# An attention block on eight cores: order of the projections, of the transfers and of the max units

**Profile.** One profiled execution on the slowest core, in us unless ns is written; L12 is line 12 of the kernel. 1 busy time (PEld: TensorE's weight loads), 2 busy tenths in 40 slices (PEclk: granted clock), 3 DMA queues, 4 the chain that ended last, 5 costly groups with the idle time before them and its releaser, 6 DMA issues.

```text
span 170.3 us, 3550 instructions; the slowest of 8 cores (164.8 to 170.3 us)
## 1 busy us (share of the span) xinstructions
PE 147.1 (86%) x1328; PEld 97.7 (57%) x1328; DVE 110.8 (65%) x295; ACT 79.6 (47%) x152; POOL 45.8 (27%) x110
## 2 busy tenths in 40 slices
PE   0479989999999999895899929999998899998743
PEld 0369768886576775662455515555665675665321
DVE  3797874674969679576879926889982330045351
ACT  3228796741133251216448306475668665483310
POOL 4475909700030302000222301223223530222000
PEclk9999999999999999999789975999999999999985
DMA  6798864659752541542454774000000000000003
GB/s 146 226 308 283 248 178 123 194 119 272 208 149 67 136 78 18 159 119 75 126 61 58 183 220 171 4 2 4 0 4 2 4 2 4 0 4 0 0 0 123
DMA packets 15928, 17.35 MB, mean 102 GB/s; under 512 B 2656, under 2 KB 12384, under 8 KB 15656
## 3 DMA queue, kind: packets, MB, share of 16 engines
q1 hardware_dynamic: 15912, 17.14, 37.7%
HBM read 7.93 MB, written 0.52 MB: 50 GB/s over the span
## 4 chain that ended last, share of the span: by engine, by line
PE 64%; DVE 17%; ACT 9%; DMA 4%; POOL 2%; issue 2%; SPq 0%; DVEq 0%; ACTq 0%; POOLq 0%
PE banks L961 11%; PE banks L1063 10%; PE banks L1016 10%; PE banks L1048 8%; PE banks L1020 8%; DVE junk L755 5%; PE banks L1071 4%; PE banks L1023 3%; DMA qs<-mt 3%; DVE rest L801 2%; DVE mx L758 2%; ACT split L565 2%; PE banks L922 2%; ACT pt L649 2%; DMA ks<-in_x 2%
## 5 line engine op out<-in xcount | busy, mean ns | idle before, releaser
L649 ACT ACTIVATE pt<-banks 128x512 f32<-128x512 f32 (+3 forms) x72 | 41.2, 599 | 29.7 <-PE banks L1048 29.0
L755 DVE CUSTOM_DVE_ANT_0 junk<-banks,strip 128x512 bf16<-128x512 f32 x64 | 42.6, 685 | 5.3 <-PE banks L961 5.1
L961 PE MATMUL banks<-ks,qs 96*128 96x512 bf16 x96 | 37.4, 407 | 3.2 <-DVE mx L755 2.3
L524 POOL TENSOR_SCALAR_AFFINE_SELECT pt<-pt 32x128 f32<-32x128 f32 x64 | 19.6, 309 | 67.7 <-ACT pt L649 67.0
L1048 PE MATMUL banks<-qs,ks 106*128 106x128 bf16 (+7 forms) x288 | 28.7, 226 | 4.4 <-DMA qs<-mt 3.3
L1048 PEld LDWEIGHTS banks<-qs,ks 106*128 106x128 bf16 x288 | 21.5, 101 | 16.1 <-issue 5.4
L758 DVE TENSOR_REDUCE mx<-banks 128x1 f32<-128x512 f32 x32 | 22.0, 687 | 5.9 <-PE banks L961 5.8
L1063 PE MATMUL banks<-pt,vg 128*32 128x128 f32 (+7 forms) x576 | 24.4, 288 | 0.6 <-POOL pt L524 0.6
L961 PEld LDWEIGHTS banks<-ks,qs 96*128 96x128 bf16 x96 | 9.3, 100 | 18.9 <-DVE mx L755 9.2
L495 POOL TENSOR_TENSOR w_lo<-ks,w_hi 128x512 fp32r<-128x512 f32 x8 | 10.3, 1285 | 30.0 <-ACT w_hi L549 30.0
L1063 PEld LDWEIGHTS banks<-pt,vg 128*32 128x32 f32 x576 | 13.3, 112 | 7.6 <-issue 2.6
(11 more groups left out here) (95 smaller groups left out, 186.0 us busy)
## 6 DMA issues: line engine op xcount, KB each, us to landing
ks<-split SPq DMA_DIRECT2D x48, 128.0 KB, 2.4
ks<-in_x SPq DMA_DIRECT2D x8, 256.0 KB, 6.2
qs<-split SPq DMA_DIRECT2D x24, 64.0 KB, 2.0
ks<-in_wk SPq DMA_DIRECT2D x4, 256.0 KB, 6.7
ks<-in_wq SPq DMA_DIRECT2D x4, 256.0 KB, 5.6
ks<-in_wv SPq DMA_DIRECT2D x1, 1024.0 KB, 9.7
wo_sb<-in_wo SPq DMA_DIRECT2D x1, 1024.0 KB, 6.8
ks<-k_rows SPq DMA_DIRECT2D x4, 160.0 KB
```

Of the source, the lines that this page charges most:

```text
L524: pool.affine_select(out=blk, in_=blk, compare_op=ALU.is_ge, fill=0.0, base=0, pattern=[[0, HG], [1, OWN]], channel_multiplier=-1).then_in ...
L649: act.activation(dst, src, ACT.Exp, scale=Q_SCALE).then_inc(s_exp, 1)
L755: dve.tensor_tensor_reduce(junk[:, AT[x] % RING, :], ring_bank(x), strip[:, :], 1.0, LOW, ALU.add, ALU.max, dst).then_inc(s_emptied, 1)
L961: pe.matmul(bank, qs[0:TERMS, t, j, i * P:(i + 1) * P], ks(t)[0:TERMS, j, c * CH:(c + 1) * CH], start=True, stop=True).then_inc(s_filled, 1)
```

**Timings so far.**

| what | before |
| --- | --- |
| median of 3 runs | 171.79 us (170.42 to 172.0) |
| span of the profiled execution, slowest core | 170.3 us (cores 164.8 to 170.3) |
| TensorE busy | 147.1 us (86%) |
| VectorE busy | 110.8 us (65%) |
| ScalarE busy | 79.6 us (47%) |
| GpSimd busy | 45.8 us (27%) |
| mean granted TensorE clock of that core | 0.953 |
| chain that ended last | TensorE 64%, VectorE 17%, ScalarE 9%, DMA 4% |

**Computes.**

```python
x = x + attention(layernorm(x), Wq, bq, Wk, bk, Wv, bv, Wo, bo)   # x: (2, 1024, 512), 32 heads of 16, causal
x = x + experts(layernorm(x), router_w, router_b, A, Bm)          # 8 experts of rank 16, top 2

# attention
q, k, v = x @ Wq.T + bq, x @ Wk.T + bk, x @ Wv.T + bv             # each split into 32 heads
scores = einsum('bhqd,bhkd->bhqk', q, k) / sqrt(16)
att = softmax(where(causal, scores, -inf))
out = einsum('bhqk,bhkd->bhqd', att, v) @ Wo.T + bo
```

**Patch.** The projections come in another order, with the value projections of tiles 0 and 1 as one interleaved pair at the start, and Wv is loaded in four pieces between the tiles of x. The four stacks become one tensor, are filled one after the other, and the mask rows of rounds 1 to 3 are copied by one pair of transfers; the max rows of round 1 are loaded right behind them. The first two parts of every q are moved by transfers that ScalarE issues. Of the max units of rounds 1, 2 and 3, now 19, 12 and 6 are done ahead of the round before, where it was 16 in each; the ring has 44 items among the projections.

```diff
-PROJ = [("k", 0, 0), ("k", 1, 0), ("k", 2, 0), ("k", 0, 1), ("q", 0, 0), ("k", 2, 1), ("k", 1, 1),
-        ("v", 0, 0), ("v", 1, 0), ("v", 2, 0), ("v", 3, 0), ("q", 1, 0), ("v", 4, 0), ("q", 2, 0),
-        ("k", 3, 0), ("v", 5, 0), ("v", 6, 0), ("q", 3, 0), ("v", 7, 0), ("k", 3, 1)]
+PROJ = [("v", 0, 0), ("v", 1, 0), ("k", 0, 0), ("v", 2, 0), ("v", 3, 0), ("k", 0, 1), ("q", 0, 0),
+        ("k", 1, 0), ("v", 4, 0), ("k", 1, 1), ("q", 1, 0), ("v", 5, 0), ("k", 2, 0), ("k", 2, 1),
+        ("v", 6, 0), ("q", 2, 0), ("k", 3, 0), ("q", 3, 0), ("k", 3, 1), ("v", 7, 0)]
 NPROJ
...
-TILES_AT = {(0, 0): (0, 1), (0, 4): (2,), (0, 8): (3,), (0, 16): (4,), (1, 2): (5,), (1, 11): (6,), (2, 9): (7,)}
+TILES_AT = {(2, 0): (3,), (3, 0): (4,), (3, 6): (5,), (4, 0): (6,), (4, 6): (7,)}
...
-PIECES = [("k", 0), ("k", 1), ("k", 2), ("q", 0), ("q", 1), ("q", 2), ("k", 3), ("q", 3)]
-PLACES = (0, 1, 2, 3, 0, 3, 2, 1)
+PIECES = [("k", 0), ("q", 0), ("k", 1), ("q", 1), ("k", 2), ("q", 2), ("k", 3), ("q", 3)]
+PLACES = (0, 1, 2, 3, 0, 1, 2, 3)
...
-CUT_AFTER = {2: [("wv", 0), ("wv", 1)], 3: [("w", 4)], 4: [("wv", 2), ("wv", 3)], 10: [("w", 5)], 12: [("w", 6)],
-             15: [("w", 7)]}
+CUT_AFTER = {8: (4,), 11: (5, 6), 14: (7,)}
...
-LAST_UNITS = TT - 1
-EARLY = 16
+LAST_UNITS = TT + 3
+EARLY = (NU, 19, 12, 6)
...
-ROOMS = {9: 6, 10: 6, 11: 2, 12: 5, 13: 3, 14: 2, 15: 2, 16: 6, 17: 1, 18: 6, 19: 3}
+ROOMS = {9: 3, 10: 1, 11: 6, 12: 4, 13: 4, 14: 7, 15: 1, 16: 4, 17: 1, 18: 4, 19: 9}
...
-        items = [("max unit", t + 1, v) for v in range(EARLY, NU)]
+        items = [("max unit", t + 1, v) for v in range(EARLY[t + 1], NU)]
...
-            items += [("max rows", t + 1)] + [("max unit", t + 2, v) for v in range(2, EARLY)]
+            items += [("max rows", t + 1)] + [("max unit", t + 2, v) for v in range(2, EARLY[t + 2])]
...
+        def stack_free(queue, t):
+            if t == 2:
+                queue.wait_ge(s_xh, len(DVE_NORMS))
+                queue.wait_ge(s_xh_late, len(ACT_NORMS))
+            if t == 3:
+                queue.wait_ge(s_whi, len(PIECES))
+                queue.wait_ge(s_wlo, len(PIECES))
+                queue.wait_ge(s_vhi, KC)
+                queue.wait_ge(s_vlo, KC)
+        def move_part(queue, n, part):
+            kind, t, c = PROJ[CUTS[n]]
+            b = n % SB
+            for term in range(NTERMS):
+                if kind == "k" and K_PART[term] == part:
+                    queue.dma_start(ks(t)[term:TERMS:NTERMS, :, c * CH:(c + 1) * CH], split[:, b, part, :]).then_inc(s_moved[b], 16)
+                if kind == "q" and Q_PART[term] == part:
+                    queue.dma_start(qs[term:TERMS:NTERMS, t, :, :], split[:, b, part, 0:NQ]).then_inc(s_moved[b], 16)
...
             load_x(0)
             load_x(1)
+            load_wv(0)
+            load_wv(1)
             load_x(2)
+            load_wv(2)
+            load_wv(3)
+            load_x(3)
             load_weight(0)
-            load_x(3)
             load_x(4)
+            sp.dma_start(bias_qk[:, 0, :], bq).then_inc(s_bias, 16)
+            sp.dma_start(bias_qk[:, 1, :], bk).then_inc(s_bias, 16)
             load_x(5)
-            load_weight(1)
             load_x(6)
             load_x(7)
+            load_weight(1)
             load_weight(2)
             load_weight(3)
-            sp.dma_start(bias_qk[:, 0, :], bq).then_inc(s_bias, 16)
-            sp.dma_start(bias_qk[:, 1, :], bk).then_inc(s_bias, 16)
-            sp.dma_start(wv_stage[:, :, :], wv).then_inc(s_wv, 16)
...
-            def mask_rows(t):
-                sp.dma_start(ks(t)[MASK_ROW:ROWS], k_rows[:, :].unsqueeze(1).to_broadcast([TT + MROWS, HT, L])).then_inc(s_rows[t], 16)
-                sp.dma_start(qs[MASK_ROW:MAX_ROW, t, :, :],
-                             q_rows[:, :].unsqueeze(1).to_broadcast([TT, HT, NQ])).then_inc(s_rows[t], 16)
+            def mask_rows(t0, t1):
+                k_all = stacks[MASK_ROW:ROWS, t0:t1, :, :].rearrange("p t j l -> p (t j) l")
+                q_all = qs[MASK_ROW:MAX_ROW, t0:t1, :, :].rearrange("p t j n -> p (t j) n")
+                sp.dma_start(k_all, k_rows[:, :].unsqueeze(1).to_broadcast([TT + MROWS, (t1 - t0) * HT, L])).then_inc(s_rows[t0], 16)
+                sp.dma_start(q_all, q_rows[:, :].unsqueeze(1).to_broadcast([TT, (t1 - t0) * HT, NQ])).then_inc(s_rows[t0], 16)
             def move_parts(n):
-                kind, t, c = PROJ[CUTS[n]]
-                if t == 2:
-                    sp.wait_ge(s_xh, len(DVE_NORMS))
-                    sp.wait_ge(s_xh_late, len(ACT_NORMS))
-                if t == 3:
-                    sp.wait_ge(s_whi, len(PIECES))
-                    sp.wait_ge(s_wlo, len(PIECES))
-                    sp.wait_ge(s_vhi, KC)
-                    sp.wait_ge(s_vlo, KC)
-                b = n % SB
-                of = K_PART if kind == "k" else Q_PART
-                for part, ready in enumerate((s_q1, s_q2, s_q3)):
-                    sp.wait_ge(ready, n + 1)
-                    for term in range(NTERMS):
-                        if of[term] == part and kind == "k":
-                            sp.dma_start(ks(t)[term:TERMS:NTERMS, :, c * CH:(c + 1) * CH], split[:, b, part, :]).then_inc(s_moved[b], 16)
-                        elif of[term] == part:
-                            sp.dma_start(qs[term:TERMS:NTERMS, t, :, :], split[:, b, part, 0:NQ]).then_inc(s_moved[b], 16)
+                kind, t, _ = PROJ[CUTS[n]]
+                stack_free(sp, t)
+                if kind == "k":
+                    sp.wait_ge(s_q1, n + 1)
+                    move_part(sp, n, 0)
+                    sp.wait_ge(s_q2, n + 1)
+                    move_part(sp, n, 1)
+                sp.wait_ge(s_q3, n + 1)
+                move_part(sp, n, 2)
+            move_parts(0)
             load_weight(4)
-            move_parts(0)
-            move_parts(1)
-            move_parts(3)
-            move_parts(4)
             load_weight(5)
+            for n in range(1, 4):
+                move_parts(n)
             load_weight(6)
-            move_parts(2)
-            move_parts(6)
-            move_parts(5)
-            move_parts(7)
+            for n in range(4, 6):
+                move_parts(n)
             load_weight(7)
-            move_parts(8)
             sp.wait_ge(s_pool, POOL_CONSTS - 2)
             sp.wait_ge(s_masks, 2)
-            mask_rows(0)
+            mask_rows(0, 1)
+            for n in range(6, 8):
+                move_parts(n)
             load_max_rows(sp, 0)
-            for n in range(9, NSPLIT):
+            for n in range(8, NSPLIT):
                 move_parts(n)
-            for t in range(1, NT):
-                mask_rows(t)
+            mask_rows(1, NT)
+            load_max_rows(sp, 1)
...
-            load_max_rows(sp, 1)
...
-            for i in range(3):
-                inverse_deviation(i, i + 1)
-            weight_low(0)
+            pool.memset(vg[:, :, 0:H, HD], 1.0).then_inc(s_pool, 1)
+            pool.memset(vg[:, :, H, :], 1.0).then_inc(s_pool, 1)
+            inverse_deviation(0, 1)
+            inverse_deviation(1, 2)
+            wv_low(0)
+            inverse_deviation(2, 3)
+            wv_low(1)
+            wv_low(2)
             inverse_deviation(3, 4)
+            wv_low(3)
             inverse_deviation(4, 5)
             inverse_deviation(5, 6)
-            weight_low(1)
+            weight_low(0)
             inverse_deviation(6, 7)
-            weight_low(2)
             inverse_deviation(7, 8)
-            weight_low(3)
-            pool.memset(vg[:, :, 0:H, HD], 1.0).then_inc(s_pool, 1)
-            pool.memset(vg[:, :, H, :], 1.0).then_inc(s_pool, 1)
-            for u in CUT_AFTER:
-                for what, n in CUT_AFTER[u]:
-                    (weight_low if what == "w" else wv_low)(n)
+            for n in range(1, STAGE):
+                weight_low(n)
+            for n in range(STAGE, len(PIECES)):
+                weight_low(n)
...
+            def move_q(u):
+                n = CUTS.index(u)
+                stack_free(act, PROJ[u][1])
+                act.wait_ge(s_q1, n + 1)
+                move_part(act, n, 0)
+                act.wait_ge(s_q2, n + 1)
+                move_part(act, n, 1)
+            wv_high(0)
             xT_high(0)
+            xT_high(1)
+            wv_high(1)
+            wv_high(2)
+            wv_high(3)
             weight_high(0)
-            xT_high(1)
             xT_high(2)
             xT_high(3)
             normalise_x(4)
+            act.wait_ge(s_pool, POOL_CONSTS)
+            copy_v(0)
+            copy_v(1)
+            normalise_x(5)
+            xT_high(4)
+            part_1(2)
+            xT_high(5)
+            normalise_x(6)
+            part_2(2)
+            normalise_x(7)
+            copy_v(3)
+            xT_high(6)
+            xT_high(7)
             weight_high(1)
-            normalise_x(5)
             weight_high(2)
+            copy_v(4)
             weight_high(3)
```

(156 more changed lines are left out.)

**Effect.** Run time went up by 1.3%.

| what | before | after |
| --- | --- | --- |
| median | 171.39 us (4 runs) | 173.47 us (173.34 to 174.09, 4 runs) |
| ratio to before | | 1.0126, 95% interval 1.0085 to 1.0167 |
| span of the profiled execution, slowest core | 170.3 us | 171.3 us (cores 167.5 to 171.3) |

The change made the kernel 1.3% slower; 167.0 us was forecast. The median of before differs from the one shown further up, as one more run was taken beside the changed kernel.

What follows compares the result with a forecast made beforehand. TensorE's work was taken to bound the projections, with a 3.3 us wait for max rows before round 1. Sum: 171.8 - 3.3 - 1 - 1.5 + 1 = 167.0 us, 8 times in 10 within 163.5 to 171.0.

Steps and rivals of the forecast that it cites:

- Step (a): Start of round 1: max rows issued before the late weights' loads, near 90 us; 3.3 us saved plus about 1 us clock loss.
- Step (b): Start of the projections: values of tiles 0 and 1 first, five full projections done near 27.6 us; 1.5 us gained.
- Step (c): Max units: round 0 loses 7, round 2 gains 10, 3 more among the projections, where VectorE is full; 1 us lost.
- Step (d): Projections: ScalarE issues 20 transfers but is under half busy there; nothing on the path, no time counted.
- The other side: Projections: units behind the last, VectorE's load and ScalarE's issues stall TensorE, 5 us lost, clock falls; 173.5 us, chance 0.13.

**Why the prediction was wrong.**

**The main cause.** The kernel got slower for two reasons. ScalarE has to start every cut (the splitting of a k or q result into three parts), and it is held by the five transfers that it now issues behind every q; and starting with the values makes the beginning later. Together these cost more than the early max rows bring. The size: the old projections with the early max rows and nearly the same late units took 0.982 of before; the change took 1.013. It differs from that mainly in the order of the projections, the start and ScalarE's transfers (and in three more units among the projections and one copy of mask rows for three rounds), so these cost about 3.1%, 5.3 us of 171.4. Up to the start of round 1 that is 3.3 us in the median of the eight cores (96.6 to 99.9 us) and 5.0 in the slowest (96.9 to 101.9).

The start accounts for 1.4 us of it in the median core and 3.2 in the slowest (first unit at 41.6 and 43.6 us, with 40.2 and 40.4 before). The rest lies between the first max unit and round 1, which took 58.4 us where that other kernel took 56.3. ScalarE's issues cost 3.0 us there: with GpSimd issuing the same transfers it was 55.4 us, so without them the new order would have been 0.9 us faster in this stretch, not 2.1 slower.

This was shown by the stages and not by the whole time: with GpSimd issuing, the ratio, 1.0095, had an interval of 0.999 to 1.020, because that run's first unit came 2.3 us later than the changed kernel's, for a reason that lay ahead of the first of these transfers. In the two of its cores where the first unit came at 41.5 and 42.2 us, round 1 began at 97.2 and 97.8 us, earlier than in any core of the changed kernel (98.5 to 101.9). And in the old order of the projections ScalarE's issues cost 2.0 us of that stretch, but nothing that could be told in the whole time (0.998, 0.990 to 1.006).

**Step (a), the wait for the max rows of round 1 goes, 4.3 us gained: held.** With that order of the queue alone the kernel took 168.8 us, 0.978 of before, 3.8 us less. The clock's part was real too: in four of the eight cores of the kernel before, the granted clock fell to half at the start of round 1, and that round took 18.4 to 19.3 us there against 17.1 in the others; with the early rows it did not fall there in any core and the round took 17.1 to 17.4. In the changed kernel the rows were issued 0.2 us behind their copy, where it had been 6.6 us, but at 94.0 us and not near 90, as the later projections had pushed the copy back to 93.8.

**Step (b), the start, 1.5 us gained: wrong, and of the wrong sign.** It said that five full projections would be done near 27.6 us; the fifth ended at 30.6 us in the median core and 32.7 in the slowest. VectorE was taken to be as busy as before there; in fact it stood idle for 20.8 us before the first unit, where it had been 13.0. The chain of the changed kernel at the start, in its slowest core (start, length, what), shows what it overlooked:

```profile
1.72 7.13 DMA ks<-in_wv
8.87 0.63 ACT wv_hi L564
9.50 0.49 ACT xT_hi L551
10.02 0.69 DVE xT_lo L726
...
12.16 5.50 PE banks L1051 x13
```

ScalarE takes the first piece of Wv ahead of the first transposed tile, the piece landed 7.1 us behind its issue, and all of VectorE's ordered work stood behind ScalarE. TensorE then spent 5.5 us on 13 matmuls, 0.42 us each, with the clock shown as granted in full, where in the kernel before, at 29 us, 24 took 5.49. How long this half rate lasts goes with how late the core is. The fastest core of the changed kernel (first fence below) was at full rate from 12.5 us on and had its first unit at 40.6 us; the slowest (second fence) still ran two matmuls at half rate at 16.2 us and had it at 43.6:

```profile
12.45 0.62 PE L1051 MATMUL banks<-wv_hi,xT_hi 128*128 128x512 f32 x2
```

```profile
16.16 1.03 PE L1051 MATMUL banks<-wv_hi,xT_hi 128*128 128x512 f32 x2
```

With the values first, the cuts start 7 us later in the median core (the first at 24.0 us, with 17.2 before), so four instead of seven of twelve lie ahead of the first unit, and VectorE's work between it and round 0 grows by 9 us.

**Step (c), units and VectorE's load, 1 us lost: the mechanism was there, its size was not read from the stages.** Step (c) counted three more units, some 2 us; VectorE's work ahead of round 0 grew by 9.0 us, as three cuts came behind the first unit too. Moving three units out of the last projection changed nothing in the time (1.0108), moving ten into round 2 nothing either (0.9818 with, 0.9777 without). Taking some 3.6 us of cuts off VectorE shortened the time from the first unit to round 1 by 1.8 us, though it left the ratio at 1.0107, with a first unit 0.7 us later. So this load is a part of the loss, smaller than what it adds to VectorE's work. The units moved into round 2 made it 2.7 us longer and rounds 0 and 1 only 1.2 and 1.9 us shorter, and a spell of half clock turned up at the start of round 3, which costs up to 1.6 us to the end (37.1 and 35.5 us in two cores with and without it). Ahead of it stood a pause that the late units made: in the 4 us before round 3 TensorE was busy 2.5 us, where it had been 3.6. This was not counted.

**Step (d), ScalarE's transfers, "nothing on the path": with (b), this is the step that failed.** It put the 20 issues at nothing, and they cost 3.0 us between the first max unit and round 1. It argued from a share: ScalarE was under half busy. ScalarE works in order, and is not free because it is idle on average: five issues of 0.62 us stood as one block of 3.1 us ahead of the next cut, the share of ScalarE's issuing in the chain was 5%, 8.6 us, and the time from the first unit to round 0 fell by 4 us wherever these issues went, to SyncE's queue or to GpSimd (of which round 0 gave 1.2 back in the latter case). The Trainium skill, in "DMA: Bandwidth & Descriptors", section "Issuing engines are not separate DMA queues", says that issuing from several engines saves only the issuing time, "which is usually small relative to the DMA itself". By the first half the trace agrees: on ScalarE's queue they landed after 2.5 us, on SyncE's after 2.0 before. The second half does not carry over here: six issues in a row took 3.7 us while each transfer landed 2.0 us after its issue, and the queue of issues was the scarce thing. With all parts on SyncE's queue the changed kernel took 1.039 of before, because the first unit and then the mask rows came late, and the max rows of round 1, issued right behind these, landed 7 to 10 us after their issue.

**The other side,** slower at 173.5 us by VectorE's load, ScalarE's issues and a falling clock, named what happened, but was given 0.13, because each part of it was weighed by itself and by busy shares. That its figure was met within 0.1 us is in part luck. It had 5 us lost in the projections; from the first unit to round 0 they lost 6.7 and ahead of it 1.4. It had the gains as forecast; round 0 alone gave 8.0. The clock fell in the projections (0.96 from the first unit to round 0, with 1.00 before), but not over the kernel: the mean of the slowest core was 0.968, with 0.953 before.

**What stays open.** The two pieces, 1.4 and 2.1 us, add up to 3.5 in the median core where 3.3 are to be explained, as medians of single stages do not add up exactly. Round 1 itself took 16.3 us where it was 15.5 in the old order with the same late units; no run says why. The merged mask-row transfers were not tried alone, nor was the start, so which part of it costs what (the values first, or Wv in four pieces) is argued from the chain. Why TensorE reaches its full rate between 12 and 17 us, according to the core, was not settled; waits for Wv and x from memory fit, but were only argued. A kernel with the early max rows and q's transfers on GpSimd, in the old order, was not tried.

**What to carry to other kernels.**

Before giving an engine transfers to issue, look at what stands right behind them in its order, and price the block of issues (here 5 times 0.62 us) against that, not against its busy share. Where an engine has idle time early and is full later, an order that starts its work later can be a loss even if TensorE is as busy at the start: here 9 us of VectorE's work moved, and taking 3.6 of it away gave 1.8 back. A change that bundles a sure gain (one line of queue order, 2.2%) with a new order can hide the gain entirely; try the line alone first.

**What was not expected of the hardware.**

- An issue costs the engine that makes it about the same anywhere: 0.62 us on ScalarE (five in 3.1 us), 0.62 to 0.64 us on SyncE (six in 3.7 to 3.8 us), 0.52 to 0.56 us on GpSimd (five in 2.61 to 2.80 us).
- An issue can itself be held up: with all of q's parts on SyncE's queue, two transfers of 4 KB issued right behind the pair for the mask rows of three stacks took 4.2 and 4.7 us to issue and 7.4 and 10.0 us to land, where it was 0.57 us and 2.2 to 3.2 us in the changed kernel, some 8 us behind that pair.
- The granted clock fell to half, from 2.4 to 1.2 GHz, for 3.4 us around the start of round 3 in seven of eight cores after the change, in four with the late units in the old order, and in none of the kernel before. In the 4 us ahead of that round TensorE was busy 2.5 us in every core of the two kernels with the late units, and 3.6 in those of the kernel before; so the same pause came before a fall in some cores and not in others.
- At the start TensorE's matmuls of 512 columns came 0.42 us apart, later 0.23, while the profile gave the granted clock as 1.00 for both.
